# A three-layer graph network on one core: single-pass turns, plain f32 edge tiles, shorter message windows and a reordered set-up

## The chip, the cores and the metric

The kernel runs on one core of one Trainium2 chip. The metric is the device time of one execution in microseconds (us). Three runs of the kernel before took 3023.05, 3028.83 and 3029.77 us: a median of 3028.83 us.

## The reference

There are 100000 nodes with 128 features each and 25000 edges, sorted by destination. The rows are layer-normalised and cut at zero, three graph layers follow (128 to 256, 256 to 256, 256 to 128 features), and the input is added to the log-softmax of the last one.

```python
def sage(h, Wl, bl, Wr):
    agg = segment_sum(h[src], dst) / maximum(count(dst), 1)
    return agg @ Wl.T + bl + h @ Wr.T

h = maximum(layernorm(x), 0)
h = relu(batch_norm(sage(h, Wl0, bl0, Wr0), gamma0, beta0))
h = relu(batch_norm(sage(h, Wl1, bl1, Wr1), gamma1, beta1))
out = x + log_softmax(sage(h, Wl2, bl2, Wr2))
```

Batch norm needs the mean and variance over all nodes, so a layer cannot start before the one ahead of it has ended. Drawn from the reference's own set-up, no group of 256 consecutive nodes receives more than 89 edges; the mean is 64.

## The kernel before

**Tiling.** Nodes go in 391 blocks of 256 (two nodes per partition; the last block is shorter). Edges go in 98 edge tiles of 256 (two times 128). Each layer runs two kinds of work that are interleaved: edge tiles and node blocks, about one edge tile for four node blocks.

**An edge tile.** POOL gathers the 256 source rows with two indirect transfers (`gather`, L645 to L664; layer 1 reads `x`, the others the rows `z` of the layer before). TensorE turns them (`turn`, L746 to L769: a transpose of 128x128 against the identity, four per tile in layers 2 and 3). ScalarE applies batch norm and relu while it copies the result out of PSUM (`copy_hT`, L901). TensorE multiplies by the left weights (`product`, L771 to L817). The result, divided by the count and with the destination in one more column, is stored to `y` in DRAM. There are three slots for gathered rows, so the gather of tile i waits for the turn of tile i - 3.

**A node block.** SP loads its rows (`load_rows`, L561) and a window of 128 message rows of `y` that begins at the block's first edge (`load_window`, L568). VectorE compares the destinations in the window with the node numbers of the block and writes a 0/1 matrix (`select`, L1196). TensorE turns the rows, multiplies the window by the 0/1 matrix and adds the product with the right weights in the same PSUM tile. In layers 1 and 2 ScalarE copies and squares the result, VectorE adds up the squares (`sums`, L1237) and SP stores it to `z`. In layer 3 ScalarE and VectorE make the log-softmax, POOL loads the block's `x` (`load_x`, L681) and SP stores the output.

**Precision.** An f32 matmul is issued as two instructions. Layer 2 is split instead (`SPLIT[1]`): VectorE makes a rounded part and a rest of each operand under the type fp32r (`upper` and `lower`, L1180 to L1194, and `win_hi` and `win_lo` in `select`), and TensorE multiplies hi by hi, lo by hi and hi by lo, one instruction each (L803 to L807). Node blocks and edge tiles are both done so. The parts of the weights, `w_hi` and `w_lo`, are made in the set-up (L1104 to L1107).

**Order.** Every engine runs a list of stages (`pipeline`, L411). A stage has an offset: at step n it works on block n + offset. An edge stage runs on every fourth step. So the offset tells how far ahead of the others a stage is put in its engine's queue: `gather` has offset STORE[l] + 21 in layer 1 and STORE[l] + 11 in layers 2 and 3, the turn of an edge tile STORE[l] + 7. On POOL in layer 3 the gathers share the queue with `load_x`, which waits until the output of an earlier block is done.

**Set-up.** SP loads `src`, `dst` and `dst` moved by one (L497 to L501: each as one transfer of 97 rows and one of the rest). VectorE turns them into f32 and counts descents; a flag says whether the edges must be sorted (here they need not be). The destinations go to DRAM and come back moved by one row (L521 to L529). A chain on VectorE (L1029 to L1088) finds the first and last edge of each node, `inv_cnt`, the columns `src_col`, `dst_col`, `inv_col`, and for each block its first edge: the count of row ends below a threshold, then a gather of the rows found (L636), then a count in them. These starts go through DRAM into one line (L534 to L538). From them comes `apart_flag` (L1092 to L1102), which every engine reads (`runs_apart`, L352): it chooses between running all edge tiles first, with further windows for blocks of more than 128 edges, and the interleaved order (`passes`, L430). Only then does the first gather start.

Of the kernel before, what the change touches and what calls it, by code (L numbers as in the profile page):

```python
# [5 lines left out]
F32 = mybir.dt.float32  # L6
# [11 lines left out]
def gnn_kernel(nc, x, src, dst, Wl0, bl0, Wr0, gamma0, beta0, Wl1, bl1, Wr1, gamma1, beta1, Wl2, bl2, Wr2, out):  # L18
# [14 lines left out]
    WINDOWS = 12  # L33
    ROWS0 = 12
# [23 lines left out]
    start_dram = nc.dram_tensor("starts", [PAIRS, GROUPS], I32, kind="Internal").ap()  # L58

    with ExitStack() as ctx:  # L60
# [13 lines left out]
        ident = sb("ident", [P, P])  # L74
        ones = sb("ones", [P, P])
# [3 lines left out]
        w_raw = sb("w_raw", [P, 6, 2, HID])  # L79
# [15 lines left out]
        next_i = sb("next_i", [P, ROW], I32)  # L95
        next_f = sb("next_f", [P, ROW])
# [31 lines left out]
        start_i = sb("start_i", [P, GROUPS], I32)  # L128
# [7 lines left out]
        before_f = sb("before_f", [1, BLOCKS])  # L136
# [15 lines left out]
        x_in = w_raw[:, :, 1, :]  # L152
# [15 lines left out]
        x_rows = rows_in[:, :, :].rearrange("p u (h f) -> p (u h) f", h=2)  # L168
# [11 lines left out]
        z_sb = sb("z_sb", [P, U, 2 * HID])  # L180
# [6 lines left out]
        t_sb = w_raw[:, :, 0, :].rearrange("p u (j f) -> p u j f", j=2)  # L187
# [20 lines left out]
        s_start = sem("s_start")  # L208
# [53 lines left out]
        for l in range(3):  # L262
            for kind, into in (("e", edge), ("n", node)):
# [70 lines left out]
        META_SORTED = 3  # L334
        META_ENDS = 10
        META_DIAG = 11
        META_LINE = 15
        META_COARSE = 18
        META_INV = 26
        META_COLS = 27  # L340
        META_START = 28
        MORE_READY = 10
# [994 lines left out]
```

## Time and profile before

| | us |
|---|---|
| median of three runs | 3028.83 |
| the profiled execution, its own time | 3020.66 |
| its span, first to last instruction | 3019.0 |
| TensorE, weight loads, VectorE, ScalarE busy | 2870.4, 2699.8, 2737.6, 2723.7 |
| POOL busy | 1103.4 |
| mean granted clock | 0.985 of full |

The set-up takes the first 70 us or so, layer 1 runs to about 988 us, layer 2 from there to 2118 us, layer 3 to the end. Four engines are busy for nine tenths of the span, so the shares alone do not say which of them holds a layer: that is read from the repeating pattern within each. In the timeline a line stands for one instruction or for a run of equal ones ("x4"), with start, duration, engine, line, output and inputs. PEld is the weight load that goes ahead of each matmul. Durations of neighbours overlap, so what one instruction costs its engine is the distance from its start to the next start.

### The profile page before, as it was taken

The numbers are of one execution on the slowest core, as the hardware profiler recorded it, in microseconds if no ns is written. First come the engines' busy times: TensorE is split into PE (matmuls) and PEld (weight loads), VectorE is DVE, ScalarE is ACT, GpSimd is POOL, SyncE is SP. The second block draws the span as 40 slices with busy tenths as digits, with TensorE's granted clock in tenths as the row PEclk, the third lists the DMA queues.
The fourth block names the chain that finished last, engine by engine and source line by source line (L and its number), as shares of the span: only waits on it lengthen the run. The fifth ranks groups of instructions, "written<-read, shape, count | busy, mean of one in ns | idle before, by whom it ended". The sixth has DMA issues, their size and how long they took to land.

```text
span 3019.0 us, 99220 instructions
## 1 busy us (share of the span) xinstructions
PE 2870.4 (95%) x21392; PEld 2699.8 (89%) x21393; DVE 2737.6 (91%) x9282; ACT 2723.7 (90%) x8134; POOL 1103.4 (37%) x1057
## 2 busy tenths in 40 slices
PE   1899999999999799999999999999899999999999
PEld 0688888888888799999999999999799999999998
DVE  3899999999998699999999999999588888878788
ACT  1799999999999699999999999998699999999999
POOL 2322222222220444444444444430444444444441
PEclk8899999999999899999999999999899999999999
DMA  1798888888887799999999999997899999999998
GB/s 41 228 276 274 273 273 274 272 275 272 275 272 251 214 279 277 282 278 276 283 277 281 279 276 283 277 279 245 239 313 305 307 309 301 309 304 308 300 309 280
DMA packets 613208, 824.67 MB, mean 273 GB/s; under 512 B 56870, under 2 KB 384804, under 8 KB 613092
## 3 DMA queue, kind: packets, MB, share of 16 engines
q1 hardware_dynamic: 572164, 707.54, 75.6%
q0 software_dynamic: 40928, 115.88, 13.1%
q8 instruction: 37, 0.61, 0.1%
q14 instruction: 79, 0.65, 0.1%
HBM read 502.24 MB, written 320.96 MB: 273 GB/s over the span
## 4 chain that ended last, share of the span: by engine, by line
PE 79%; DMA 10%; issue 4%; DVE 3%; ACT 2%; POOL 1%; POOLq 0%; SPq 0%; DVEq 0%; ACTq 0%
PE ps_z L806 18%; PE ps_z L815 17%; PE ps_z L787 14%; PE ps_t L768 8%; DMA edge_rows<-z,idx_ring 7%; PE ps_z L783 6%; PE ps_m L806 5%; PE ps_m L815 4%; PE ps_m L768 3%; PE ps_t L759 3%; POOL edge_rows L662 1%; DMA edge_rows<-z,src_col 1%; DVE z_sb L1268 1%; ACT z_sq L944 1%; ACT n_hT L914 1%
## 5 line engine op out<-in xcount | busy, mean ns | idle before, releaser
L914 ACT ACTIVATE n_hT<-ps_t,shift_c,scale_c 128x256 f32<-128x256 f32 x1564 | 835.4, 566 | 98.8 <-PE ps_t L768 97.8
L815 PE MATMUL ps_z<-wT,n_hT 128*128 128x128 f32 (+1 forms) x4692 | 816.5, 310 | 0.2 <-ACT n_hT L914 0.2
L815 PEld LDWEIGHTS ps_z<-wT,n_hT 128*128 128x128 f32 x4692 | 677.6, 191 | 42.8 <-ACT n_hT L914 0.6
L787 PE MATMUL ps_z<-win,sel 128*128 128x256 f32 (+1 forms) x3128 | 645.0, 328 | 0.0
L662 POOL DMA_INDIRECT edge_rows<-z,idx_ring x330 | 510.0, 1545 | 206.6 <-POOL idx_ring L657 143.5
L1237 DVE TENSOR_TENSOR acc_sq<-acc_sq,z_sq 128x512 f32<-128x512 f32 (+1 forms) x782 | 531.8, 680 | 10.6 <-ACT z_sq L937 9.6
L935 ACT ACTIVATE z_sb<-ps_z 128x512 f32<-128x512 f32 (+1 forms) x782 | 472.7, 604 | 61.2 <-PE ps_z L806 28.3
L787 PEld LDWEIGHTS ps_z<-win,sel 128*128 128x128 f32 x3128 | 472.2, 191 | 24.0
L768 PE MATMUL ps_t<-ident,rows_in 128*128 128x128 f32 x3128 | 470.7, 273 | 6.2 <-DMA rows_in<-z 6.2
L657 POOL COPY idx_ring<-src_col 128x2 int32 x246 | 168.0, 683 | 840.2 <-DVE e_h_rows L1157 438.4
L937 ACT ACTIVATE z_sq<-ps_z 128x512 f32<-128x512 f32 (+1 forms) x782 | 473.4, 605 | 0.0
L806 PE MATMUL ps_z<-w_hi,n_hT_hi 128*128 128x256 f32 x1564 | 443.0, 283 | 0.0
L806 PE MATMUL ps_z<-w_hi,n_hT_lo 128*128 128x256 f32 x1564 | 442.8, 283 | 0.0
L806 PE MATMUL ps_z<-w_lo,n_hT_hi 128*128 128x256 f32 x1564 | 442.5, 283 | 0.0
L768 PEld LDWEIGHTS ps_t<-ident,rows_in 128*128 128x128 f32 x3128 | 366.3, 141 | 6.6 <-DMA rows_in<-z 6.6
L1202 DVE TENSOR_SCALAR sel<-node_of_col,block_base,win 128x256 f32<-128x256 f32 x782 | 319.5, 409 | 7.7 <-DMA win<-y 6.4
L944 ACT ACTIVATE z_sq<-w_raw,neg_max 128x128 f32<-128x128 f32 (+1 forms) x782 | 305.1, 397 | 0.0
L1245 DVE TENSOR_TENSOR w_raw<-ps_z,bias 128x256 f32<-128x256 f32 x391 | 166.1, 425 | 151.9 <-PE ps_z L815 133.3
L806 PEld LDWEIGHTS ps_z<-w_lo,n_hT_hi 128*128 128x128 f32 x1564 | 300.0, 192 | 0.0
L806 PEld LDWEIGHTS ps_z<-w_hi,n_hT_lo 128*128 128x128 f32 x1564 | 299.7, 192 | 0.0
L806 PEld LDWEIGHTS ps_z<-w_hi,n_hT_hi 128*128 128x128 f32 x1564 | 299.4, 191 | 0.2
L491 POOL DMA_DIRECT2D w_raw<-in_x x195 | 145.0, 744 | 404.0 <-DVE z_sb L1268 394.1
(175 smaller groups left out, 6158.9 us busy)
## 6 DMA issues: line engine op xcount, KB each, us to landing
z<-z_sb SPq DMA_DIRECT2D x390, 512.0 KB
rows_in<-z SPq DMA_DIRECT2D x390, 512.0 KB
win<-y SPq DMA_DIRECT2D x782, 128.5 KB
y<-y_sb SPq DMA_DIRECT2D x196, 257.0 KB
rows_in<-in_x SPq DMA_DIRECT2D x195, 256.0 KB, 3.6
w_raw<-in_x POOLq DMA_DIRECT2D x195, 256.0 KB
out_dram<-z_sb SPq DMA_DIRECT2D x195, 256.0 KB
win<-y SPq DMA_DIRECT2D x391, 64.5 KB
```

The costliest lines, as they stand in the source:

```text
L662: pool.indirect_dma_start(out=edge_rows[:, u, a * K_IN[l]:(a + 1) * K_IN[l]], out_offset=None, in_=source, in_offset=bass.IndirectOffsetOn ...
L768: mm = pe.transpose(ps[:, (2 * c + j) * P:(2 * c + j) * P + q], a, ident[0:q, 0:q])
L783: pe.matmul(ps[0:q, j * W:(j + 1) * W], sel_r[:, v, j, 0:q], part[:, v, 0:W], start=(j == 0 and part is win_hi), stop=False, skip_group_ch ...
L787: pe.matmul(ps[0:q, j * W:(j + 1) * W], sel[:, v, j, 0:q], win[:, u, 0:W], start=(j == 0), stop=False, skip_group_check=True)
L806: mm = pe.matmul(ps[0:q, j * W:(j + 1) * W], h[:, p, c, j, 0:q], wt[:, side, c, 0:W], start=(kind == "e" and j == 0 and c == 0 and h is hi ...
L815: mm = pe.matmul(ps[0:q, j * W:(j + 1) * W], hT, wT[:, 2 * l + (kind == "n"), c, 0:W], start=(kind == "e" and j == 0 and c == 0), stop=(j ...
L914: ins = act.activation(r.hT_sb[:, v, c, :, 0:q], a, ACT.Relu, bias=shift_c[:, l - 1, c:c + 1], scale=scale_c[:, l - 1, c:c + 1], accum_out ...
L935: act.activation(z_sb[0:q, u, :], ps_z[v][0:q, :], ACT.Copy).then_inc(r.out, 1)
L937: act.activation(z_sq[0:q, v, :], ps_z[v][0:q, :], ACT.Square).then_inc(r.sq, 1)
L944: ins = act.activation(z_sq[0:q, v, j * COUT:(j + 1) * COUT], t_sb[0:q, u, j, :], ACT.Exp, bias=neg_max[0:q, u, j:j + 1], accum_out=exp_su ...
L1202: ins = dve.tensor_scalar((sel_r if SPLIT[l] else sel)[:, v, :, :], node_of_col[:, :, :], block_base[:, bass.ds(i, 1)], win[:, u, W:W + 1] ...
L1237: dve.tensor_tensor(acc_sq[0:q, :], acc_sq[0:q, :], z_sq[0:q, v, :], ALU.add).then_inc(r.acc, 1)
```

## The change

Four edits, and some moves of buffers that they need.

1. Edge tiles of layer 2 are multiplied in plain f32; `upper` and `lower` of the edge tiles are gone. Node blocks of layer 2 stay split.
2. The turns of layers 2 and 3 run under the type fp32r: input, identity (a copy of it, `ident_r`) and output are read as fp32r. Layer 1's stay f32.
3. A window has 96 message rows in place of 128; a block with more than 96 edges sets the flag.
4. The set-up is ordered anew: `dst` moved either way is loaded from the input, half of the loads are issued by ScalarE's queue, the chain to the row search comes first, the starts are moved into one line by TensorE, the flag is the sixth step and not the ninth or tenth of its chain, and the first three edge tiles of layer 1 are gathered before the flag is read (into a buffer of their own place, `edge_x`). `w_hi`, `w_lo` and `ident_r` are made after layer 1's batch norm. In layers 2 and 3 `gather` has offset STORE[l] + 15.

```diff
+    SPAN = 96
 ...
+        ident_r = sb("ident_r", [P, P], F32R)
 ...
+        edge_x = hT_of["e"][:, :, 1, :, :].rearrange("p u j f -> p u (j f)")
 ...
@@ SP
-            for a, t in ((src, src_i), (dst, dst_i)):
-                sp.dma_start(t[0:PAIRS - 1, :], ...)
-                sp.dma_start(t[PAIRS - 1:PAIRS, 0:LAST_ROW], ...)
-            sp.dma_start(next_i[0:PAIRS - 1, :], ...)
-            sp.dma_start(next_i[PAIRS - 1:PAIRS, 0:LAST_ROW - 1], ...)
+            sp.dma_start(dst_i[0:PAIRS - 1, :], ...)
+            sp.dma_start(dst_i[PAIRS - 1:PAIRS, 0:LAST_ROW], ...)
+            sp.dma_start(prev_i[1:PAIRS - 1, :], ...)
+            sp.dma_start(prev_i[PAIRS - 1:PAIRS, 0:LAST_ROW + 1], ...)
+            sp.dma_start(prev_i[0:1, 1:ROW], ...)
 ...
-            sp.dma_start(dst_prev[1:PAIRS, :], flat[ROW - 1:EPAD - 1]...).then_inc(s_shift, 16)
-            sp.dma_start(dst_prev[0:1, 1:ROW], flat[0:ROW - 1]...).then_inc(s_shift, 16)
-            sp.dma_start(dst_next[0:PAIRS, :], flat[1:EPAD + 1]...).then_inc(s_shift, 16)
 ...
-            sp.dma_start(start_dram, start_i[0:PAIRS, :]).then_inc(s_start, 16)
-            sp.wait_ge(s_start, 16)
-            sp.dma_start(start_line[0:1, :], start_dram...).then_inc(s_start, 16)
 ...
-                        sp.dma_start(win[:, u, 0:W + 1], y_dram[l][bass.ds(start, P), :]).then_inc(n.win[u], 16)
+                        sp.dma_start(win[0:span, u, 0:W + 1], y_dram[l][bass.ds(start, span), :]).then_inc(n.win[u], 16)
@@ POOL
+            for i in range(R):
+                for a in range(2):
+                    pool.indirect_dma_start(out=edge[0].rows_in[:, i, a * CIN:(a + 1) * CIN], ..., in_=x, ...)
             apart = runs_apart(pool)
 ...
-                passes(pool, apart, [(0, STORE[l] + (21 if l == 0 else 11), gather)], pool_stages)
+                passes(pool, apart, [(0, STORE[l] + (21, 15, 15)[l], gather)], pool_stages)
@@ PE
+            pe.wait_ge(s_meta, META_START)
+            for g in range(GROUPS):
+                mm = pe.transpose(ps_m[1][0:1, 0:PAIRS * GROUPS]..., start_c[0:PAIRS, g:g + 1], ident[0:PAIRS, 0:PAIRS])
+            mm.then_inc(s_meta_pe, 1)
 ...
-                                mm = pe.transpose(ps[:, (2 * c + j) * P:(2 * c + j) * P + q], a, ident[0:q, 0:q])
+                                at = ps[:, (2 * c + j) * P:(2 * c + j) * P + q]
+                                if l == 0:
+                                    mm = pe.transpose(at, a, ident[0:q, 0:q])
+                                else:
+                                    mm = pe.transpose(at.bitcast(F32R), a.bitcast(F32R), ident_r[0:q, 0:q])
 ...
-                                pe.matmul(ps[0:q, j * W:(j + 1) * W], sel[:, v, j, 0:q], win[:, u, 0:W],
+                                pe.matmul(ps[0:q, j * W:(j + 1) * W], sel[0:k, v, j, 0:q], win[0:k, u, 0:W],
 ...
-                        if SPLIT[l]:
+                        if SPLIT[l] and kind == "n":
                             pe.wait_ge(r.parts, i + 1)
 ...
-                    pe.wait_ge(s_w_parts, 2)
+                    pe.wait_ge(s_w_parts, 3)
@@ ACT
+            act.dma_start(next_i[0:PAIRS - 1, :], ...).then_inc(s_edges, 16)
+            act.dma_start(next_i[PAIRS - 1:PAIRS, 0:LAST_ROW - 1], ...).then_inc(s_edges, 16)
+            act.dma_start(src_i[0:PAIRS - 1, :], ...).then_inc(s_src, 16)
+            act.dma_start(src_i[PAIRS - 1:PAIRS, 0:LAST_ROW], ...).then_inc(s_src, 16)
 ...
-                        after(act, r.parts if SPLIT[l] else r.prod, i, R)
+                        after(act, r.parts if SPLIT[l] and kind == "n" else r.prod, i, R)
@@ DVE
-            dve.wait_ge(s_edges, 96)
+            dve.wait_ge(s_edges, 112)
+            link(dve.tensor_copy(dst_f[:, :], dst_i[:, :]))
+            dve.tensor_copy(dst_next[:, :], next_i[:, :]).then_inc(s_flag_dve, 1)
+            dve.tensor_copy(dst_prev[:, :], prev_i[:, :])
 ...
+            dve.wait_ge(s_src, 32)
             dve.tensor_copy(src_f[:, :], src_i[:, :])
 ...
+            link(dve.tensor_scalar(diag[R_, R_], ident[R_, R_], dst_f[R_, ROW - 1:ROW], None, ALU.mult))
             link(dve.tensor_tensor(run_a[R_, :], dst_f[R_, :], dst_prev[R_, :], ALU.not_equal))
             link(dve.tensor_tensor(run_a[R_, :], run_a[R_, :], edge_no[R_, :], ALU.mult))
+            dve.wait_ge(s_meta_pe, 1)
+            link(dve.tensor_copy(diag[R_, R_], ps_m[1][R_, R_]))
+            for g in range(GROUPS):
+                ins = dve.tensor_scalar(earlier[R_, R_], diag[R_, R_], thresholds[R_, g:g + 1], ..., accum_out=coarse[R_, g:g + 1])
+            ...
+            dve.tensor_copy(coarse_i[R_, :], coarse[R_, :]).then_inc(s_coarse, 1)
 ...
+            dve.wait_ge(s_meta_pe, 5)
+            more_step(dve.tensor_copy(start_f[:, :], ps_m[1][0:1, 0:PAIRS * GROUPS]), 1)
+            more_step(dve.tensor_copy(start_line[:, :], start_f[:, :]), 2)
+            more_step(dve.tensor_tensor(more_f[:, :], start_f[:, 1:BLOCKS + 1], start_f[:, 0:BLOCKS], ALU.subtract), 3)
+            more_step(dve.tensor_tensor(late[:, :], start_f[:, 0:BLOCKS], stored_before[:, 0:BLOCKS], ALU.is_gt), 4)
+            more_step(dve.scalar_tensor_tensor(out=wide[:, :], in0=more_f[:, :], scalar=float(SPAN), in1=late[:, :], ..., accum_out=any_f[:, :]), 5)
+            more_step(dve.tensor_copy(apart_flag[:, :], any_f[:, :]), 6)
 ...
-                                [(1, STORE[1] + 4, upper), (1, STORE[1] + 3, lower), (-1, STORE[1] - 1, message_sums)],
+                                [(-1, STORE[1] - 1, message_sums)],
 ...
                         dve.memset(acc_sq[:, :], 0.0).then_inc(s_bn, 1)
+                        dve.tensor_copy(w_hi[:, :, :, :], wT[:, 2:4, :, :]).then_inc(s_w_parts, 1)
+                        dve.wait_ge(s_w_parts, 1)
+                        dve.tensor_tensor(w_lo[:, :, :, :], wT[:, 2:4, :, :], w_hi[:, :, :, :].bitcast(F32), ALU.subtract).then_inc(s_w_parts, 1)
+                        dve.tensor_copy(ident_r[:, :], ident[:, :]).then_inc(s_w_parts, 1)
```

## Rows read from the trace of the kernel before

**Rows 1.** The page's first line.
```profile
span 3019.0 us, 99220 instructions
```
**Rows 2.** Busy time by stretch: layer 2, then layer 3; clock, DMA share, GB/s last.
```profile
1300.00:2000.00 700.00, 700.00 (x5960) 700.00 (x5959) 699.61 (x1677) 642.29 (x1801) 325.67 (x185) 1.00 0.91 280
2200.00:2900.00 700.00, 666.07 (x5891) 655.45 (x5889) 568.84 (x2093) 662.03 (x2327) 301.89 (x389) 1.00 0.99 306
```
**Rows 3.** Timeline of one node block of layer 2, weight loads.
```profile
1500.73 0.46 PEld L768 LDWEIGHTS ps_t<-ident,rows_in 128*128 128x128 f32 x4
...
1501.16 0.19 PEld L783 LDWEIGHTS ps_z<-win_hi,sel_r 128*128 128x128 f32 x1
...
1501.63 0.19 PEld L806 LDWEIGHTS ps_z<-w_hi,n_hT_hi 128*128 128x128 f32 x1
...
1503.08 0.46 PEld L768 LDWEIGHTS ps_t<-ident,rows_in 128*128 128x128 f32 x4
```
**Rows 4.** The same timeline on VectorE.
```profile
1502.29 0.68 DVE L1237 TENSOR_TENSOR acc_sq<-acc_sq,z_sq 128x512 f32<-128x512 f32 x1
...
1504.69 0.68 DVE L1237 TENSOR_TENSOR acc_sq<-acc_sq,z_sq 128x512 f32<-128x512 f32 x1
...
1508.09 0.69 DVE L1193 TENSOR_TENSOR e_hT_lo<-e_hT,e_hT_hi 128x512 fp32r<-128x512 f32 x1
```
**Rows 5.** Timeline of layer 1: f32 matmuls of 256 columns, weight loads.
```profile
502.34 0.84 PEld L815 LDWEIGHTS ps_z<-wT,n_hT 128*128 128x128 f32 x4
...
503.20 0.84 PEld L815 LDWEIGHTS ps_m<-wT,e_hT 128*128 128x128 f32 x4
```
**Rows 6.** Timeline of layer 2's end: short turns; eight matmuls of one column.
```profile
2106.86 0.44 PE L768 MATMUL ps_t<-ident,rows_in 80*128 80x80 f32 x4
2107.13 0.39 PE L783 MATMUL ps_z<-win_hi,sel_r 128*128 128x256 f32 x1
...
2113.65 0.98 PEld L836 LDWEIGHTS ps_m<-ones,acc_y 128*128 128x128 f32 x8
```
**Rows 7.** Timeline of one node block of layer 3, weight loads.
```profile
2500.30 0.47 PEld L768 LDWEIGHTS ps_t<-ident,rows_in 128*128 128x128 f32 x4
...
2502.08 0.47 PEld L768 LDWEIGHTS ps_t<-ident,rows_in 128*128 128x128 f32 x4
```
**Rows 8.** Waits from 2200 to 2900 us: us in total, times, longest.
```profile
PE ps_m L768 <- DMA edge_rows<-z,idx_ring: 33.4, 47, 2.3
...
ACT n_hT L914 <- PE ps_t L768: 21.8, 40, 2.0
```
**Rows 9.** Timeline of the set-up.
```profile
17.26 0.29 DVE L984 CAST src_f<-src_i 128x256 f32<-128x256 int32 x1 [17.13 <-DMA next_i<-in_dst]
...
30.33 0.43 DVE L1033 TENSOR_TENSOR run_a<-dst_f,dst_prev 98x256 f32<-98x256 f32 x1 [9.16 <-DMA dst_next<-dst_rows]
...
37.88 0.17 DVE L1062 CAST coarse_i<-coarse 98x4 int32<-98x4 f32 x1
...
48.21 0.16 DVE L1083 SCALAR_TENSOR_TENSOR start_i<-coarse,fine 98x4 int32<-98x4 f32 x1
...
56.83 0.14 DVE L1101 CAST apart_flag<-any_f 1x1 int32<-1x1 f32 x1
...
58.19 1.23 DVE L1107 TENSOR_TENSOR w_lo<-wT,w_hi 128x1024 fp32r<-128x1024 f32 x1
...
63.65 1.02 POOL L662 DMA_INDIRECT edge_rows<-in_x,src_col  x1 [19.32 <-issue]
...
67.63 0.48 DVE L1118 BATCH_NORM_STATS2 edge_ln_stats<-edge_rows 128x6 f32<-128x128 f32 x2 [8.21 <-DMA edge_rows<-in_x,src_col]
```
**Rows 10.** Busy time from 4 to 8 us, columns as in Rows 2.
```profile
4.00:8.00 4.00, 0.00 (x0) 0.00 (x0) 0.00 (x0) 0.00 (x0) 2.06 (x6) 1.00 0.07 23
```
**Rows 11.** Timeline between layers 1 and 2.
```profile
989.69 0.48 DVE L1313 MEMSET acc_sq<- 128x512 f32 x1
...
993.08 0.71 PEld L768 LDWEIGHTS ps_m<-ident,edge_rows 128*128 128x128 f32 x4 [6.04 <-DMA edge_rows<-z,src_col]
```

More of the change, by code:

```diff
@@ L273, in gnn_kernel @@
                     r.rows_in, r.loaded = x_rows, x_loaded
+                if kind == "e" and l == 0:
+                    r.rows_in = edge_x
                 r.turned = sem(f"{kind}{l}_turned")
@@ L332, in gnn_kernel @@
         BN_STEPS = 11
[L334 to L342, printed above, removed]
+        META_DST = 1
+        META_UNSORTED = 2
+        META_DIAG = 3
+        META_ENDS = 12
+        META_LINE = 16
+        META_INV = 25
+        META_COLS = 26
+        META_START = 27
+        FLAG_READY = 6
+        MORE_READY = 11
         WINDOW = [6, 5, 11]
@@ L639, in _ @@
             pool.wait_ge(s_meta, META_COLS)
+            for i in range(R):
+                for a in range(2):
+                    pool.indirect_dma_start(out=edge[0].rows_in[:, i, a * CIN:(a + 1) * CIN], out_offset=None, in_=x,
+                                            in_offset=bass.IndirectOffsetOnAxis(ap=src_col[:, 2 * i + a:2 * i + a + 1], axis=0),
+                                            bounds_check=N - 1, oob_is_err=False).then_inc(edge[0].loaded[i], 16)
             apart = runs_apart(pool)
@@ L645, in gather @@
                 def gather(i, u, t, v, w):
+                    if l == 0 and isinstance(i, int) and i < R:
+                        pool.sem_inc(e.idx, 1)
+                        return
                     if l > 0 and isinstance(i, int) and i == 0:
@@ L707, in _ @@
                 mm.then_inc(q_cols, 1)
+            pe.wait_ge(s_meta, META_DIAG)
+            pe.matmul(ps_m[1][0:PAIRS, 0:PAIRS], ones[0:PAIRS, 0:PAIRS], diag[0:PAIRS, 0:PAIRS],
+                      start=True, stop=True).then_inc(s_meta_pe, 1)
             pe.wait_ge(s_meta, META_ENDS)
@@ L712, in _ @@
             mm.then_inc(s_meta_pe, 1)
-            pe.wait_ge(s_meta, META_DIAG)
-            pe.matmul(ps_m[1][0:PAIRS, 0:PAIRS], ones[0:PAIRS, 0:PAIRS], diag[0:PAIRS, 0:PAIRS],
-                      start=True, stop=True).then_inc(s_meta_pe, 1)
             pe.wait_ge(s_meta, META_LINE)
@@ L1079, in _ @@
             for g in range(GROUPS):
[L1080 removed]
+                dve.tensor_scalar(earlier[R_, :], found_row[R_, g, :], thresholds[R_, g:g + 1], None, ALU.is_lt, ALU.add,
                                   accum_out=fine[R_, g:g + 1]).then_inc(s_chain, 1)
                 dve.wait_ge(s_chain, GROUPS + g)
[L1083 removed]
+            dve.scalar_tensor_tensor(out=start_c[R_, :], in0=coarse[R_, :], scalar=float(ROW), in1=fine[R_, :],
                                      op0=ALU.mult, op1=ALU.add).then_inc(s_meta, 1)
[L1086 removed]
+            assert done[0] == META_COLS
             def more_step(ins, n):
```

153 lines of the change are left out of this document (76 added, 77 removed).

## The prediction

> **What bounds the kernel now.** I read three things in turn: the busy times of a steady stretch of each layer, to see which engines can be the bound; the starts within one repeat of the pattern, to get what each piece costs; and the waits, to see who is late. The profiled execution took 3020.66 us with a span of 3019.0 [rows 1], 8.2 us under the median of 3028.83. The change is summed as a difference and put on the median. A measurement of this kernel can tell about 0.2%, 6 us, from no change.
>
> One group of work is four node blocks and one edge tile. Layer 2 issues 4x20 + 16 = 96 matmul instructions a group, so 5960 in 700 us are 62.1 groups of 11.28 us; layer 3 issues 4x16 + 12 = 76, so 5891 are 77.5 groups of 9.03 us [rows 2].
>
> Layer 2 is held by TensorE, with VectorE close behind. A node block costs TensorE 1503.08 - 1500.73 = 2.35 us: 0.43 for four turns, 0.47 for four window products, 1.45 for twelve split products [rows 3]. An edge tile adds 0.43 + 1.45 = 1.88, so a group is 4x2.35 + 1.88 = 11.28, just what was counted. VectorE needs 2.40 us a block [rows 4]; for the edge tile it adds about 0.60 (adding up messages, of the same shape as the square sums), 0.61 for the rest and 0.40 for the rounded part: 11.2. ScalarE is busy for 642 of 700 us, 10.35 a group.
>
> In layer 3 TensorE's own work is 1.78 us a block [rows 7]. An edge tile adds four turns (0.43) and eight instructions at 0.111 (0.89), so a group needs 8.44 of the 9.03 us. The rest is waiting for gathered edge rows: 33.4 us shown as such, in 47 of 77 groups [rows 8]. ScalarE then waits 21.8 us in 700 for turns, 0.28 a group, and is otherwise full: its own floor is 9.03 - 0.28 = 8.75.
>
> Layer 1 is not touched in what holds it: VectorE's and ScalarE's stages stay, and a comparison over 96 partitions has the same 256 elements in each. I cost it at nothing.
>
> **Edge tiles of layer 2 in plain f32.** The twelve split products (1.45 us) become four f32 matmuls of 256 columns, eight instructions. In layer 1 four such instructions start 0.86 us before the next four, 0.215 each [rows 5]. Eight cost 1.72: **+0.27 us a group** on TensorE, the engine that holds the layer. VectorE loses 1.01 us and falls to about 10.2, which by itself moves nothing.
>
> **The turns under fp32r.** Layer 2 makes 20 a group. A turn costs 0.43/4 = 0.1075 us now [rows 3]. No row shows an fp32r turn, nor any fp32r instruction of fewer than 256 columns. The low bound: an fp32r product of 256 columns costs 1.45/12 = 0.121 [rows 3], so 128 columns would be half, 0.060. The bound for no gain: 0.1075. The high bound: a full f32 matmul of 128 columns, two instructions of 0.111, or 0.222. What a turn is paced by decides. The short turns at layer 2's end, 80 columns moved and 128 loaded, take 0.27/4 = 0.0675 each [rows 6]; f32 turns therefore go with the columns moved, which a single-pass type can halve, and not with the load. But eight matmuls of a single column take 0.98/8 = 0.12 each [rows 6], so there the load is the pace, and whether an fp32r turn loads like a turn or like a matmul no row says. I take the middle of gain and no gain, 0.084: -0.0235x20 = **-0.47 us a group**.
>
> The Trainium skill's page "TensorE: Matmul & The Clock Gate", section "LDWEIGHTS (loading the stationary operand)", says that a load takes its columns divided by 1.2 in nanoseconds, whatever its rows, which makes 107 ns for 128 columns and would leave the turns as they are. The one-column matmuls agree with it and the short turns do not; by that rule the sum would be rival A's.
>
> Layer 2 together: -0.47 + 0.27 = -0.20 a group, over 97 groups **-19 us**. TensorE's group becomes 11.08, above VectorE's 10.2 and ScalarE's 10.35. At 0.060 it is 10.60 and -66 us; at 0.1075 it is +26 us; at 0.222 it is +0.27 + 20x0.1145 = 2.56 a group, +248 us.
>
> **Gathers four steps earlier.** In layer 2 POOL has no other stage and waits for the slot alone, so the offset changes nothing. In layer 3 the gather stands behind `load_x`, which follows the output of earlier blocks; four steps are 9 us more lead, against waits whose longest is 2.3 us [rows 8]. The slot is freed by a turn another four steps ahead, so the new place is not held up by it. TensorE's stall goes, and ScalarE is late next: 9.03 to 8.75. I take 0.23 of the 0.28, as the log in ScalarE's list still waits on its own exponential; over 95 groups **-22 us**, bounds 0 and -27. Faster turns add nothing here, since TensorE at 8.44 is already below ScalarE.
>
> **96 rows.** A window is a quarter smaller. No window wait is among the long ones, a load is issued three (layers 1 and 2) or six blocks ahead of its comparison, and matmuls and comparisons keep their columns: nothing by itself. It takes about 66 KB of some 2.75 MB off a group of layer 3, 2.4%. The flag stays down, since no block has more than 89 edges.
>
> **Set-up.** The edges arrive at 17.26 and the first statistics run at 67.63 [rows 9]. Between 4 and 8 us the transfers move 23 GB/s at a share of 0.07, one engine of sixteen [rows 10]. The new loads still have three transfers of 97 rows, now from two queues; I take the arrival of `src`, on which the flag of sorted edges waits, as unchanged.
>
> The Trainium skill's page "DMA: Bandwidth & Descriptors", section "Why a DMA increments its semaphore by 16 and not by 1", says that a transfer is spread over the largest number up to 16 that divides its rows, so 97 rows go to one engine and 96 to all: the trace agrees with the first, and no run here yet shows the second.
>
> From there: the copies of `dst` are done earlier (-0.9 us), and the round trip for moved destinations goes (VectorE stood 9.16 us before L1033). `coarse_i` needs the flag's branch, 0.3 + 0.9 for `diag` and `run_a`, 0.3 for the copy and 4x0.36 for the counts: at about 22.7 in place of 37.88. The row search (7 us) then lies beside the rest of the chain, which I add up from its starts as 12 us, then four counts (2.3), TensorE's turn of the starts (0.7) and six steps (2.7): the flag at about 40.5 in place of 56.9. After it VectorE has five steps left (2.7), ending at 43.2. From its last step before (`w_lo`, done at 59.4) to 67.63 it read the flag, jumped and waited for the gather; the jump is hidden in those 8.2 us and is at least 1.3 (as at the first flag). I take 4. The gather no longer counts: issued at about 35, it lands before 40 (63.65 to 67.63 was 4.0). So the first statistics run near 47: **-20 us**, bounds -16 and -23.
>
> The weights' parts (about 2 us) move behind layer 1's batch norm, which ends at 990.2; the first turn of layer 2 waits for its gather until 993.08 [rows 11]. 0.7 + 1.23 [rows 9] + 0.3 end at 992.4: nothing, with 0.7 us to spare; uncovered it would cost 2.2 us.
>
> **Sum.** -20 - 19 - 22 = **-61 us: 2968 us**.
>
> **Rivals.**
> A. *The turns gain nothing*: their pace is the load, or the reading of the tiles under another type leaves the instruction as it was. For it: the one-column matmuls. Against it: the short turns. -20 + 26 - 22 = -16: **3013 us**. At 0.121, the pace of the fp32r products, layer 2 would pay 26 more, 3039.
> B. *Transfers hold layer 3*: its DMA share is 0.99 at 306 GB/s [rows 2], and earlier gathers only move the lateness to rows or windows. Against it: only the edge gather, last issued, is waited for. -20 - 19 = -39: **2990 us**.
> C. *An fp32r turn of 128 columns costs more than the f32 turn*, up to a two-instruction matmul. For it: all fp32r rows have 256 columns. Against it: the type halves instructions there. Layer 2 pays 248; in layer 3 TensorE becomes 8.44 + 2.29 = 10.73 a group, +1.70x95 = 161; less 20: +389, **3418 us**. It decides from about 0.116 us a turn, where the loss in layer 2 (26 + 1940x0.0085 = 42) eats the other two gains.
>
> **How the numbers follow.** The forecast, turns between 0.060 and 0.095: 0.62. A: 0.16, of which 0.04 lies so near 0.121 that it comes out the same or slower. B: 0.12. C: 0.08. Something that I do not see: 0.02, counted as slower. Faster: 0.62 + 0.12 + 0.12 = 0.86; same 0.03; slower 0.11. The lower end is turns at 0.060: -20 - 66 - 22 = -108, 2921. The upper end takes in B and A: 3015. Outside lie C, the worst of A and what is beyond full gain.
>
> **What would show it.** Right: turns of layers 2 and 3 start 0.07 to 0.09 us apart; layer 2's groups take 11.1 us with VectorE at about nine tenths busy; layer 3's take 8.8, with no wait of TensorE for `edge_rows` and ScalarE at 97%; the flag near 41 and the first statistics near 47. Wrong: turns at 0.11 or more; a new wait for rows or windows in layer 3; POOL held before its first gather in the loop; a wait of layer 2's first turn for the weights' parts.

## The result, and the profile after

The changed kernel took 2976.76 us, the median of four runs (2965.88 to 2979.70), against 3028.27 for the kernel before beside it: a ratio of 0.9824 with a 95% interval of 0.9809 to 0.9838, so **51.5 us faster**, where 61 were forecast. The profiled execution took 2976.19 us, 44.5 us under that of before.

The page's first line and engine totals, after:

```profile
span 2974.4 us, 98088 instructions
PE 2844.4 (96%) x21004; PEld 2637.9 (89%) x21005; DVE 2663.2 (90%) x9089; ACT 2724.4 (92%) x8134; POOL 1056.7 (36%) x1057
```

Where the time went is read by laying marks of the two timelines side by side: the first product with the right weights of a node block in layer 1, the last product of layers 1 and 2 (the one that adds up the squares for the batch norm, `ps_m<-ones,acc_sq`), the first turn of layers 2 and 3, the end.

| stretch | before | after | difference | forecast |
|---|---|---|---|---|
| start to layer 1's first node product | 102.28 | 80.09 | -22.2 | -20 |
| layer 1, to its last product | 883.5 | 883.5 | 0 | 0 |
| layer 1 to 2 | 7.29 | 9.93 | +2.6 | 0 |
| layer 2, first turn to last product | 1122.7 | 1113.4 | -9.3 | -19 |
| layer 2 to 3 | 7.02 | 7.16 | +0.1 | 0 |
| layer 3, first turn to the end | 896.2 | 880.3 | -15.9 | -22 |

The set-up on VectorE, against [rows 9]:

```profile
17.82 0.29 DVE L1023 CAST src_f<-src_i 128x256 f32<-128x256 int32 x1 [1.97 <-DMA src_i<-in_src]
...
23.08 0.17 DVE L1081 CAST coarse_i<-coarse 98x4 int32<-98x4 f32 x1
...
41.27 0.14 DVE L1134 CAST apart_flag<-any_f 1x1 int32<-1x1 f32 x1
...
43.60 0.55 DVE L1139 TENSOR_TENSOR before_i<-more_r,more_f 1x391 int32<-1x391 f32 x1
...
47.50 0.49 DVE L1150 BATCH_NORM_STATS2 edge_ln_stats<-e_hT 128x6 f32<-128x128 f32 x2 [3.35 <-issue]
```

The sources still arrive at 17.8, the counts come 14.8 us earlier, and the first statistics 20.1 us earlier. In its last bracket nothing is late any more: VectorE stood 3.35 us with all it needed, between its last table and its first instruction of layer 1.

A node block of layer 2, weight loads, against [rows 3]:

```profile
1501.56 0.41 PEld L794 LDWEIGHTS ps_t<-ident_r,rows_in 128*128 128x128 f32 x4
1501.92 0.19 PEld L811 LDWEIGHTS ps_z<-win_hi,sel_r 96*128 96x128 f32 x1
...
1502.38 0.19 PEld L834 LDWEIGHTS ps_z<-w_hi,n_hT_hi 128*128 128x128 f32 x1
...
1503.84 0.24 PEld L794 LDWEIGHTS ps_t<-ident_r,rows_in 128*128 128x128 f32 x2
```

Four turns take 0.36 us in place of 0.43, 0.090 each, and the block 2.28 in place of 2.35.

Busy time by stretch, layer 2 and layer 3 (columns as in [rows 2]), and what TensorE and ScalarE waited for in layer 3's stretch, against [rows 8]:

```profile
1300.00:1900.00 600.00, 600.00 (x4944) 586.13 (x4944) 559.98 (x1343) 558.24 (x1559) 255.81 (x161) 1.00 0.88 270
2150.00:2850.00 700.00, 668.83 (x6047) 650.03 (x6046) 592.66 (x2150) 676.24 (x2388) 303.24 (x397) 1.00 0.99 305
```

```profile
PE ps_t L794 <- DMA rows_in<-z: 28.4, 45, 1.8
PE ps_z L843 <- ACT n_hT L947: 1.2, 7, 0.2
...
ACT n_hT L947 <- PE ps_t L794: 7.5, 11, 1.5
```

A group of layer 2 now has 92 matmul instructions, so 4944 are 53.7 groups of 11.16 us (11.28 before); TensorE is busy throughout, VectorE for 93%. Layer 3's 6047 are 79.6 groups of 8.80 (9.03 before). TensorE no longer waits for `edge_rows`; it waits for `rows_in` instead, a row that before did not have, and ScalarE's wait for turns fell from 21.8 to 7.5 us.

### The profile page after: what moved, and what is told of

It reads as the page before. It is cut to its first block, busy times and chain, and to the rows that moved or that the text cites. A ratio compares the mean times of both kernels' runs of the same rounds, so it can differ in the third digit from the quotient of the medians.

```text
span 2974.4 us, 98088 instructions
## 1 busy us (share of the span) xinstructions
PE 2844.4 (96%) x21004; PEld 2637.9 (89%) x21005; DVE 2663.2 (90%) x9089; ACT 2724.4 (92%) x8134; POOL 1056.7 (36%) x1057
## 4 chain that ended last, share of the span: by engine, by line
PE 70%; SPq 9%; ACT 8%; issue 5%; DMA 5%; DVE 3%; ACTq 0%; POOL 0%; DVEq 0%; POOLq 0%
PE ps_z L834 18%; PE ps_z L843 13%; PE ps_z L815 12%; PE ps_m L843 9%; PE ps_z L811 7%; PE ps_t L794 5%; ACT n_hT L947 4%; DMA rows_in<-z 3%; PE ps_t L781 3%; ACT z_sq L977 3%; SPq L581 3%; SPq L504 3%; SPq L582 2%; PE ps_m L794 1%; PE ps_m L792 1%
## 5 line engine op out<-in xcount | busy, mean ns | idle before, releaser
L843 PE MATMUL ps_z<-wT,n_hT 128*128 128x128 f32 (+1 forms) x4692 | 826.4, 312 | 3.0 <-ACT n_hT L947 1.6
L815 PE MATMUL ps_z<-win,sel 96*128 96x256 f32 (+1 forms) x3128 | 672.7, 337 | 0.0
L815 PEld LDWEIGHTS ps_z<-win,sel 96*128 96x128 f32 x3128 | 471.1, 190 | 24.1
L794 PE MATMUL ps_t<-ident_r,rows_in 128*128 128x128 f32 x3128 | 406.5, 253 | 40.6 <-DMA rows_in<-z 40.3
L674 POOL COPY idx_ring<-src_col 128x2 int32 x246 | 132.1, 537 | 875.4 <-DVE e_h_rows L1189 437.8
L843 PE MATMUL ps_m<-wT,e_hT 128*128 128x256 f32 (+1 forms) x1960 | 401.5, 345 | 4.9 <-ACT y_sb L959 3.5
L794 PEld LDWEIGHTS ps_t<-ident_r,rows_in 128*128 128x128 f32 x3128 | 323.8, 140 | 63.3 <-DMA rows_in<-z 44.5
L843 PEld LDWEIGHTS ps_m<-wT,e_hT 128*128 128x128 f32 x1960 | 318.7, 195 | 34.5 <-ACT y_sb L959 5.9
L1236 DVE TENSOR_SCALAR sel<-node_of_col,block_base,win 96x256 f32<-96x256 f32 x782 | 314.2, 402 | 16.6 <-DMA win<-y 15.0
L977 ACT ACTIVATE z_sq<-x_sb,neg_max 128x128 f32<-128x128 f32 (+1 forms) x782 | 305.3, 397 | 0.0
```

The costliest lines, as they stand in the source:

```text
L794: mm = pe.transpose(at.bitcast(F32R), a.bitcast(F32R), ident_r[0:q, 0:q])
L815: pe.matmul(ps[0:q, j * W:(j + 1) * W], sel[0:k, v, j, 0:q], win[0:k, u, 0:W], start=(j == 0), stop=False, skip_group_check=True)
L843: mm = pe.matmul(ps[0:q, j * W:(j + 1) * W], hT, wT[:, 2 * l + (kind == "n"), c, 0:W], start=(kind == "e" and j == 0 and c == 0), stop=(j ...
L977: ins = act.activation(z_sq[0:q, v, j * COUT:(j + 1) * COUT], t_sb[0:q, u, j, :], ACT.Exp, bias=neg_max[0:q, u, j:j + 1], accum_out=exp_su ...
L1236: ins = dve.tensor_scalar((sel_r if SPLIT[l] else sel)[0:k, v, :, :], node_of_col[0:k, :, :], block_base[0:k, bass.ds(i, 1)], win[0:k, u, ...
```

## Experiments

Each kernel is the changed kernel with the edit shown. Ratios are to the kernel before, run on the same chip beside it; the chips differ by a few us, so the ratio of the changed kernel (0.9824, and 0.9825 on a second chip) is what they are to be laid against.

| kernel | median us | ratio (95%) | layer 2 | layer 3 |
|---|---|---|---|---|
| changed, second chip | 2970.27 | 0.9825 (0.9804 to 0.9847) | 1113.6 | 870.7 |
| edge tiles split again | 2985.43 | 0.9886 (0.9859 to 0.9912) | 1120.4 | 878.1 |
| f32 turns | 3012.68 | 0.9966 (0.9953 to 0.9978) | 1151.1 | 879.4 |
| gather lead 11 | 2987.47 | 0.9877 (0.9858 to 0.9896) | 1113.2 | 894.4 |
| 128 rows | 2975.43 | 0.9845 (0.9829 to 0.9862) | 1112.5 | 877.3 |
| wait moved | 2968.22 | 0.9815 (0.9792 to 0.9839) | 1113.2 | 876.0 |
| two of three edge tiles split, wait moved | 2948.39 | 0.9755 (0.9734 to 0.9777) | 1095.8 | 868.5 |
| logarithms by twos | 2979.25 | 0.9855 (0.9833 to 0.9877) | 1114.0 | 881.9 |
| no x in layer 3 | 2966.47 | 0.9805 (0.9788 to 0.9821) | 1113.9 | 870.7 |
| no x, logarithms by twos | 2963.04 | 0.9794 (0.9778 to 0.9810) | 1114.9 | 863.6 |
| early gathers put back | 2976.92 | 0.9843 (0.9820 to 0.9865) | 1116.1 | 874.0 |

One thing has to be read first in this table: layer 2 repeats within 4 us where its code is the same, layer 3 does not. Six profiled executions with the changed kernel's layer 3 (after, its repeat, edge tiles split, wait moved, two of three split, early gathers back) took 868.5 to 880.3 us, 874.6 in the mean. The profile after was the longest of them. A difference in layer 3 of less than some 6 us from one profile tells nothing, and against the mean the change's gain there is 896.2 - 874.6 = 21.6 us; the kernel before was profiled once, so this too is known to some 6 us.

**The changed kernel again.**

> The changed kernel itself, beside the next three on the same chip, as their base. All theories: 2977 us within 6, layer 2 in 1113 us, layer 3 in 880 us.

It took 2970.27 us, 6.5 under the first chip's median, and the kernel before was 5.5 faster too. Layer 2 was as stated, layer 3 870.7, 9 us under what was stated.

**Split edge tiles back.**

```diff
-                        if SPLIT[l] and kind == "n":
+                        if SPLIT[l]:
                             pe.wait_ge(r.parts, i + 1)
...
-                                [(-1, STORE[1] - 1, message_sums)],
+                                [(1, STORE[1] + 4, upper), (1, STORE[1] + 3, lower), (-1, STORE[1] - 1, message_sums)],
```

> The changed kernel with the edge tiles of layer 2 split into two fp32r parts again, as before; the turns under fp32r, the gather lead, the 96 rows and the set-up stay. My theory (after the change TensorE is the bound of layer 2, but with the split edge tiles VectorE would be, at about 11.2 us a group): VectorE back at over 97% of layer 2, a group 11.16 to 11.25 us, the time 2977 to 2987 us. Rival (TensorE alone holds layer 2, and the plain f32 edge tiles cost 0.27 us a group): a group 10.89, layer 2 shorter by 26 us, the time about 2951 us.

Layer 2's stretch in this kernel:

```profile
1300.00:1900.00 600.00, 589.55 (x5078) 583.37 (x5077) 589.78 (x1430) 549.71 (x1535) 397.50 (x159) 0.99 0.87 266
```

5078 instructions of 96 a group are 52.9 groups of 11.34 us, with TensorE idle for 10 us. But that idle time is one single wait and no part of the repeating pattern. The wait, the copy of indices on POOL that goes ahead of the late gather, VectorE's last instruction before it ran dry, TensorE's first after the wait, and then 500 us ahead of all this:

```profile
PE ps_m L794 <- DMA edge_rows<-z,idx_ring: 10.4, 1, 10.4
...
1616.11 38.12 POOL L674 COPY idx_ring<-src_col 128x2 int32 x1 [2.68 <-PE ps_m L794]
...
1653.49 0.69 DVE L1271 TENSOR_TENSOR acc_sq<-acc_sq,z_sq 128x512 f32<-128x512 f32 x1
...
1659.40 0.74 PE L794 MATMUL ps_m<-ident_r,edge_rows 128*128 128x128 f32 x4 [10.40 <-DMA edge_rows<-z,idx_ring]
...
1100.00:1600.00 500.00, 499.95 (x4310) 494.12 (x4310) 500.00 (x1212) 466.36 (x1302) 325.74 (x135) 1.00 0.90 271
```

One copy took 38.12 us where the median of this stretch is 2.81, the gather behind it came late, and TensorE stood still for 10.4 us. VectorE's 9.1 us of waiting for turned rows came out of this stall too. Undisturbed, 4310/96 = 44.9 groups take 11.14 us, with VectorE busy throughout, just under the 11.16 to 11.25 that I had expected. TensorE has 0.27 us less to do a group than in the changed kernel, and the group is only 0.02 shorter: VectorE holds it, and the rival of a 10.89 us group falls.

By its ratio this kernel is some 18 us slower than the changed one. The pace does not explain that; the stall explains 10 us of it in the profiled execution. The ten executions spread over 2977 to 3028 us (the ratio leaves out the longest), wider than those of any other kernel here. Whether the longer ones had more such stalls is not shown, as one alone was profiled.

**f32 turns back.**

```diff
-                                    mm = pe.transpose(at.bitcast(F32R), a.bitcast(F32R), ident_r[0:q, 0:q])
+                                    mm = pe.transpose(at, a, ident[0:q, 0:q])
```

> The changed kernel with the turns of layers 2 and 3 in f32 again, all else as changed. My theory: 20 turns a group of layer 2 at 0.1075 instead of 0.090 us are 0.35 us more on TensorE, which holds it: a group 11.5, layer 2 longer by 34 us; layer 3 is ScalarE's and keeps 8.80 a group; the time about 3011 us. Rival (the gain of layer 2 was VectorE's relief, and the turns brought nothing): the time stays at 2977 us. Second rival (the turns also gave layer 3 its gain): layer 3 at 9.0 a group, the time about 3027 us.

```profile
1300.00:1900.00 600.00, 600.00 (x4767) 586.51 (x4766) 538.40 (x1298) 535.88 (x1503) 231.94 (x155) 1.00 0.84 260
2150.00:2850.00 700.00, 680.97 (x6019) 672.22 (x6020) 577.77 (x2127) 670.68 (x2363) 304.07 (x393) 1.00 0.99 305
```

4767/92 = 51.8 groups of 11.58 us; layer 2 takes 37.6 us more than after, 0.39 a group for 20 turns. Layer 3 takes 879.4, inside the spread above, at 8.84 a group. So without the shorter turns layer 2 has no gain, and layer 3 keeps its own as far as the spread lets one tell. Laid together, against before's 11.28 us a group: the turns alone give 11.14 (split edge tiles, undisturbed), the plain edge tiles alone 11.58, both together 11.16. So layer 2's gain is that of the turns, and the plain edge tiles add nothing to its pace: with them TensorE holds the layer, without them VectorE does, at nearly the same group. What they do bring is slack on VectorE, busy for 93% in place of all the time.

**Lead of 11 steps.**

```diff
-(21, 15, 15)[l]
+(21, 11, 11)[l]
```

> The changed kernel with the gathers of layers 2 and 3 at step 11 ahead again instead of 15. My theory (the earlier gather gave layer 3 its gain): TensorE waits for the edge rows again, a group of layer 3 at 9.0 us instead of 8.80, the time 2993 to 2995 us; layer 2 as it is. Rival (the shorter turns gave layer 3 its gain, or its shorter windows): the time stays at 2977 us.

```profile
2150.00:2850.00 700.00, 650.36 (x5912) 637.23 (x5910) 569.58 (x2100) 661.78 (x2336) 297.37 (x388) 0.99 0.97 299
```

```profile
PE ps_m L794 <- DMA edge_rows<-z,idx_ring: 49.6, 62, 2.6
...
ACT n_hT L947 <- PE ps_t L794: 22.1, 32, 2.1
```

77.8 groups of 9.00 us, TensorE's wait for the gathered rows is back, and ScalarE waits 22.1 us as it did before. Layer 3 takes 894.4 us against 896.2 before: with all the rest of the change in place, its gain is the lead, within the spread.

**128 rows.**

```diff
-    SPAN = 96
+    SPAN = 128
```

> The changed kernel with 128 message rows a window instead of 96. My theory (96 rows are worth nothing, as the transfers don't hold any stage): 2971 to 2983 us. Rival (layer 3 is held by its transfers, at 0.99 of the DMA engines' time, and the quarter of each window saved gave its gain): layer 3 longer by 16 us or more, the time 2993 us or over.

```profile
2150.00:2850.00 700.00, 666.47 (x6068) 648.28 (x6067) 595.36 (x2155) 679.66 (x2398) 305.06 (x399) 1.00 1.01 313
```

Layer 3 took 877.3 us, inside the spread, while the transfers carried 313 GB/s in its stretch in place of 305. The longer windows cost nothing that can be told here. The layer does not run at the most bytes its transfers can carry.

**The wait moved.** In the changed kernel TensorE waits for three counts of `s_w_parts` ahead of the branch that leads into layer 2. The timeline there, and the chain of work that ended last through the same place:

```profile
963.59 1.05 PE L874 MATMUL ps_m<-ones,acc_sq 128*128 128x1 f32 x8 [0.66 <-DVE acc_sq L1271]
...
968.28 1.23 DVE L1350 TENSOR_TENSOR w_lo<-wT,w_hi 128x1024 fp32r<-128x1024 f32 x1
969.42 0.25 DVE L1351 CAST ident_r<-ident 128x128 fp32r<-128x128 f32 x1
...
973.52 0.72 PE L794 MATMUL ps_m<-ident_r,edge_rows 128*128 128x128 f32 x4 [8.88 <-issue]
```

```profile
969.42 0.26 DVE ident_r L1351
969.68 3.84 issue
973.52 0.74 PE ps_m L794 x4
```

```diff
-                if SPLIT[l]:
-                    pe.wait_ge(s_w_parts, 3)
...
                             pe.wait_ge(s_bn, BN_STEPS * (l - 1) + BN_MOMENTS)
+                            pe.wait_ge(s_w_parts, 3)
```

> The changed kernel with one wait moved: TensorE waits for the weights' parts and the rounded identity not ahead of the jump into layer 2's code but behind it, just before the first turn. My theory (VectorE is done 0.25 us later than TensorE needed, and TensorE then still takes 3.8 us to jump and fetch, so the wait ahead of the jump costs the 2.6 us that layer 1 to 2 grew by): the first turn of layer 2 comes 7.0 to 7.4 us after the last product of layer 1 instead of 9.9, and the time falls by 2.6 to 3 us; nothing else moves. Rival (the gathered rows, or the batch norm's numbers, arrive later): 9.9 us as before, the time unchanged.

```profile
963.61 1.05 PE L873 MATMUL ps_m<-ones,acc_sq 128*128 128x1 f32 x8 [0.66 <-DVE acc_sq L1270]
...
969.44 0.25 DVE L1350 CAST ident_r<-ident 128x128 fp32r<-128x128 f32 x1
970.84 0.75 PE L795 MATMUL ps_m<-ident_r,edge_rows 128*128 128x128 f32 x4 [6.18 <-DMA edge_rows<-z,src_col]
```

VectorE is done at the same time, and the first turn comes 7.23 us after the last product in place of 9.93: the 3.84 us of "issue" are gone, and the releaser named is the gather again, as in [rows 11]. The gain in the stretch is 2.7 us, as expected; the median's 2.0 us is less than the runs can tell.

**Two of every three edge tiles split.** If TensorE holds layer 2 with plain tiles and VectorE with split ones, a mixture should beat both.

```diff
+    MIXED = (0, 1)
...
-                        if SPLIT[l] and kind == "n":
-                            pe.wait_ge(r.parts, i + 1)
+                        if SPLIT[l] and (kind == "n" or u in MIXED):
+                            pe.wait_ge(r.parts, i + 1 if kind == "n" else t * len(MIXED) + u + 1)
```

> The changed kernel with the wait moved as in the run before, and two of every three edge tiles of layer 2 split into fp32r parts, the third in plain f32. My theory (TensorE holds layer 2 at 11.16 us a group with VectorE at 10.4, and at 11.13 of work VectorE holds it in the run with all edge tiles split): TensorE 10.98, VectorE 10.9 us a group, so a group of 10.98 to 11.05, layer 2 shorter by 11 to 17 us, with the wait 13 to 20 us below the changed kernel. Rival (each split tile costs more than its work, as the run with all of them split took 11.34 a group against 11.13 of work): a group of 11.16 or more, and only the wait's 2.6 us are gained or less.

```profile
1300.00:1900.00 600.00, 600.00 (x5167) 595.09 (x5166) 596.78 (x1439) 567.37 (x1584) 311.17 (x164) 1.00 0.89 275
```

At 94.67 instructions a group these are 54.6 groups of 10.99 us, with TensorE busy throughout and VectorE for 99.5%: both bounds at once, and the rival's extra cost of a split tile is not there; the 11.34 us that it rested on held the stall. Layer 2 is 17.7 us shorter, the stretch ahead of it 3.4 us, and the median, 2948.39, is 21.9 us under the changed kernel beside it, a little more than the 13 to 20 expected. **This version beats both kernels**, at 0.9755 of before.

**Logarithms by twos.** The three runs that follow ask what holds layer 3 now.

```diff
-                        act.activation(log_sum[0:q, u, :], exp_sum[0:q, u, :], ACT.Ln).then_inc(r.log, 1)
+                        act.activation(log_sum[0:q, at:at + b, :], exp_sum[0:q, at:at + b, :], ACT.Ln).then_inc(r.log, 2)
...
-                    return [blocks(1, log), blocks(5, copy_hT), blocks(2, exponentials)]
+                    return [blocks(5, copy_hT), blocks(2, exponentials), Stage(1, log_two, TWOS, U // 2, 2)]
```

> The changed kernel with layer 3's logarithms taken for two node blocks in one instruction on ScalarE, and the subtraction behind it on VectorE likewise: ScalarE loses 2 instructions of 0.2 us a group (8.50 to 8.1 us), VectorE 2 of 0.155. My theory (ScalarE holds layer 3): a group of 8.5 to 8.6 us, as TensorE's 8.4 is next, layer 3 shorter by 16 to 24 us. Rival (the transfers hold layer 3, with 0.99 of the DMA engines' time): 8.80 a group, the time unchanged.

My forecast missed: 8.85 us a group (6009 instructions), layer 3 at 881.9, just above the spread. Groups of instructions on ScalarE in layer 3's stretch, busy time and then the idle time ahead of them, of the changed kernel:

```profile
L947 ACT ACTIVATE n_hT<-ps_t,shift_c,scale_c 128x256 f32<-128x256 f32 x636 | 324.7, 563 | 7.8 <-PE ps_t L794 7.5
L986 ACT ACTIVATE log_sum<-exp_sum 128x2 f32<-128x2 f32 x318 | 64.6, 203 | 15.9
```

and of this one:

```profile
L947 ACT ACTIVATE n_hT<-ps_t,shift_c,scale_c 128x256 f32<-128x256 f32 x633 | 322.5, 561 | 24.1 <-PE ps_t L794 15.3 <-issue 7.3 <-PE ps_z L843 0.6
L986 ACT ACTIVATE log_sum<-exp_sum 128x4 f32<-128x4 f32 x158 | 32.5, 206 | 26.0 <-ACT z_sq L977 25.9
```

In the changed kernel 676.24 us of work, 15.9 ahead of the logarithms and 7.8 ahead of turned rows fill the 700: ScalarE has nothing else to give. Here its work fell to 649.89, but the logarithms now stand straight behind the exponentials they need (26.0 us), and turned rows are late more often (24.1). TensorE in turn waits 40.3 us for `rows_in` in the stretch, against 28.4.

**Without x's transfers, and both.**

```diff
-[two(5, load_x)] * (l == 2)
+[two(5, load_x)] * 0
...
-                        dve.wait_ge(r.x[u // 2], r.here(i, u, t, 0))
```

> The changed kernel without layer 3's transfers of x (256 KB for each pair of node blocks, 512 of some 2630 KB a group; the last addition of x takes whatever the tile holds, all arithmetic stays). What is still open is what holds layer 3 after the change, since taking work from ScalarE alone gained nothing and 33% longer windows lost nothing. Theory T (the transfers hold it, with ScalarE only just behind): a group falls from 8.76 to 8.80 us to ScalarE's 8.5 to 8.6, layer 3 shorter by 15 to 25 us, TensorE's waits for rows gone. Rival S (ScalarE's 8.5 us of work with its small gaps is the bound): TensorE's waits for rows may go, but the group stays at 8.75 or more and layer 3 within 6 us.

```profile
2150.00:2850.00 700.00, 681.49 (x6105) 657.11 (x6103) 599.51 (x2168) 681.65 (x2411) 180.76 (x241) 1.00 0.86 247
```

With a fifth of the bytes gone and a DMA share of 0.86, the group is 8.71 us and layer 3 870.7: inside the spread of the kernels that move them. Theory T falls. Rival S stands as far as this goes: ScalarE's work of 681.65 us and 16.1 ahead of the logarithms leave 2.3 for late turns. It had said 8.75 or more, 0.04 too much.

> The same without x's transfers, and with the logarithms of two node blocks in one instruction as in the run of that name. Theory T (transfers first, ScalarE just behind): with both relieved TensorE's 8.4 us is next, a group of 8.4 to 8.5, layer 3 shorter than the changed kernel's by 25 to 32 us. Rival R (logarithms by twos come a step later, and the chain from products to stored rows is what got longer): a group of 8.7 or more, no better than without the twos.

```profile
2150.00:2850.00 700.00, 674.16 (x6147) 656.55 (x6146) 575.35 (x2022) 661.83 (x2267) 184.19 (x242) 1.00 0.87 249
```

80.9 groups of 8.66 us, layer 3 at 863.6, 11 us under the mean of the six. Neither theory is met: less gain than T's 25 us, more than R's none. Either relief gains nothing that can be told alone; both gain 11 us, and TensorE still has 4% and ScalarE 5% idle. What sets the last 0.25 us above TensorE's 8.4 a group was not found.

**The first gathers put back.** The changed set-up gathers the first three edge tiles as soon as `src_col` is there (36.11 us), ahead of the flag.

```diff
-            for i in range(R):
-                for a in range(2):
-                    pool.indirect_dma_start(out=edge[0].rows_in[:, i, a * CIN:(a + 1) * CIN], out_offset=None, in_=x,
...
-                    if l == 0 and isinstance(i, int) and i < R:
-                        pool.sem_inc(e.idx, 1)
-                        return
```

> The changed kernel with the gathers of layer 1's first three edge tiles put back behind the branch, where they were before; the rest of the set-up as changed. Before, the first gather came 6.8 us after the flag and the first statistics 4.0 us after that. My theory (the early gathers hide behind the set-up chain, and what is left of it then is the jump after the flag): the flag at 41.3 us as it is, the first gather at 48, the first statistics at 52 instead of 47.5 us, layer 1's first window product at 84 to 85 instead of 78.4, and the time longer by 5 to 7 us. Rival (VectorE's chain to the last table and its own jump set layer 1's start, and the gathers would be in time anyway): first statistics at 48 or earlier, the time unchanged.

```profile
41.25 0.14 DVE L1126 CAST apart_flag<-any_f 1x1 int32<-1x1 f32 x1
...
48.00 1.02 POOL L671 DMA_INDIRECT e_hT<-in_x,src_col  x1 [18.00 <-issue]
...
51.93 0.49 DVE L1142 BATCH_NORM_STATS2 edge_ln_stats<-e_hT 128x6 f32<-128x128 f32 x2 [7.80 <-DMA e_hT<-in_x,src_col]
```

The flag has not moved, POOL's first gather comes 6.6 us behind it, the first statistics at 51.93, the first window product at 85.34 in place of 78.38. The median is 6.7 us above the changed kernel's repeat, from another chip; the ratio gives 5.5. About a third of the set-up's 22.2 us is this move; the rest is put down to the shorter chain, which no run took apart.

## Why the prediction was right or wrong

The forecast's likeliest case happened, and no rival: the turns gained (A and C fall), and layer 3 was not held by transfers (B falls, by the runs with 128 rows and without x). Two of its signs of being wrong did show, a wait of TensorE for `rows_in` in layer 3 and one for the weights' parts. The total was 9.5 us too hopeful, 10 of it in layer 2, and each term can be checked.

- **Set-up, -20: right.** `coarse_i` was put at 22.7 and came at 23.08, the flag at 40.5 and came at 41.27, the statistics at 47 and came at 47.50. The other 2 us of the 22.2 lie behind the first statistics: tiles two and three were there as well, which the sum left out (with the gathers put back, these 2 us are gone). That VectorE's jump would take about 4 us once the gather was off the path was right (3.35).
- **fp32r turns, -0.47 a group: right way, the term mis-sized.** It was 0.084 us a turn; it measured 0.090, so 0.35 a group. The 0.084 was the middle of two bounds and rested on no row of such a turn, so that it came this near is luck. The step that failed is the reading that spoke for the low bound: "f32 turns therefore go with the columns moved, which a single-pass type can halve, and not with the load". For f32 it holds, but the fp32r turn does not go with the columns moved. The second and the fourth weight load of the short turns (80 columns moved, 128 loaded) at layer 2's end, then the four short turns at layer 3's end with the instruction behind them, of before (f32):

```profile
2106.87 0.14 PEld L768 LDWEIGHTS ps_t<-ident,rows_in 80*128 80x128 f32 x1
...
2107.01 0.14 PEld L768 LDWEIGHTS ps_t<-ident,rows_in 80*128 80x128 f32 x1
...
3009.20 0.39 PEld L768 LDWEIGHTS ps_t<-ident,rows_in 80*128 80x128 f32 x4
3009.52 0.52 PEld L787 LDWEIGHTS ps_z<-win,sel 128*128 128x128 f32 x4
```

  and of after (fp32r):

```profile
2078.01 0.14 PEld L794 LDWEIGHTS ps_t<-ident_r,rows_in 80*128 80x128 f32 x1
...
2078.19 0.14 PEld L794 LDWEIGHTS ps_t<-ident_r,rows_in 80*128 80x128 f32 x1
...
2964.70 0.43 PEld L794 LDWEIGHTS ps_t<-ident_r,rows_in 80*128 80x128 f32 x4
2965.08 0.52 PEld L815 LDWEIGHTS ps_z<-win,sel 96*128 96x128 f32 x4
```

  Inside a group, short turns start 0.14/2 = 0.070 apart in f32 and 0.18/2 = 0.090 under fp32r; the groups of layer 3 take 0.32 and 0.38. So fewer columns moved shorten an f32 turn (0.1075 to 0.070) and leave the fp32r turn where it is, at 0.090: there the single-pass type is even the slower one. What paces the fp32r turn stays open. The 128 columns loaded alone do not, since the f32 turns that load as many get under 0.090, and no run loads fewer. With 0.090 the sum for layer 2 would have been (-0.35 + 0.27) x 97 = -8, against the measured -9.3. The Trainium skill's page "TensorE: Matmul & The Clock Gate", section "LDWEIGHTS (loading the stationary operand)", says that a load takes its columns divided by 1.2 in nanoseconds, 107 ns for 128 columns; the trace does not agree, with 90 ns from load to load under fp32r and 70 in the short f32 turns.
- **Plain f32 edge tiles, +0.27: right.** With the turns undone, layer 2 lost 28.4 us against before where 97 x 0.27 = 26 were summed. That VectorE's relief moves nothing by itself was right. What the sum did not show is how little room it made: with split tiles VectorE holds a group at 11.14 (the prediction added up 11.2), with plain ones TensorE holds it at 11.16. The turns alone would have given (11.28 - 11.14) x 97 = 14 us, more than the two together.
- **Layer 2 together, -19: half of it.** A group came to 11.16 where 11.08 was forecast, the turns' 0.12 less a few hundredths elsewhere.
- **Lead, -22: right in size, and in the main in mechanism.** The group came to 8.80, as forecast; the profile after shows 15.9 us, the six executions 21.6 in the mean. ScalarE was busy for 96.6%, and its work and its gaps add up to the pace; that this work alone sets it is not shown, as less of it brought no gain. Not forecast: TensorE's wait went over to `rows_in` (28.4 us of the stretch, where `edge_rows` had 33.4). So the lateness did move to rows, as rival B had it, but it reached ScalarE for 7.5 us only, and the layer gained. When ScalarE was given less to do, this wait grew to 40.3 us and nothing was gained.
- **96 rows, nothing: right.**
- **Weights' parts, "nothing, with 0.7 us to spare": this step failed.** The end of the work was put 2.2 us behind the batch norm and came 2.0 behind it: 969.67, before the gathered rows that released the turn at 970.84 once the wait was moved. But I held it against the time of the first turn, not against the time at which TensorE passes the wait. The wait stands ahead of a branch, and 3.84 us pass between it and the first turn. The cost, 2.6 us, is near the 2.2 that I gave for it uncovered, by another way.

## What to carry to other kernels

Where two engines are both near the bound, a change that moves load from one to the other may change nothing but which of them holds the group; once both forms exist, mixing them until both engines are full is worth more than either. A wait placed ahead of a branch must be held against the time the engine reaches the branch, since the jump comes after it, and not against the first instruction of the code behind. A mean over a stretch can hold one single stall: before it is read as the price of a group, look whether the idle time is spread over the groups or lies in one place. And a bound that holds for one type of instruction (the columns moved, for f32 turns) is not yet one for another.

## What the runs showed of the hardware

- Between a wait that is met and the first instruction behind a branch lay 3.35 us on VectorE, 3.84 on TensorE and 6.6 on POOL; with TensorE's wait behind its branch, the first turn came 1.15 us after the same release (969.69 to 970.84), when the gather had landed.
- By starts of weight loads, four turns of 128 columns moved take 0.43 us in f32 and 0.36 under fp32r. Neighbouring turns of 80 columns moved and 128 loaded start 0.070 apart in f32 and 0.090 under fp32r: the f32 turn gets shorter with the columns moved, the fp32r turn does not.
- POOL's small copy of indices (128x2) took 0.19 us while VectorE stood idle (split tiles, 1657.44). In layer 2 its median was 0.59 us with VectorE busy for 90% (f32 turns), 0.89 at 93% (changed), 1.51 at 99.5% (mixed), 1.22 at 100% (before) and 2.81 at 100% outside the stall (split tiles). The one of 38.12 us ended at 1654.23, 0.05 us after VectorE had run out of work. It rises with VectorE's share and is not ordered by it alone; the cause was not tried.
